# Moving the last rows' output projection out of attention into the following feed-forward, whose router runs in two passes

## The chip, the cores and the metric

The kernel runs on one core of a Trainium2 chip. The metric is the time of one execution on the device, in microseconds (us). Before the change it is 1131.28 us, the median of three runs (1126.62, 1131.28, 1131.33). A further execution was profiled.

## The reference

One "macaron" layer on 2048 tokens of width 128: half a mixture-of-experts feed-forward, attention, half a feed-forward again, with the same weights in both.

```python
def layernorm(x): return (x - mean(x)) / sqrt(var(x) + 1e-5)       # over the 128 channels

def attn(x, wq, wk, wv, wo_w, wo_b):                                # 16 heads of width 8
    Q = rope(x @ wq.T); K = rope(x @ wk.T); V = x @ wv.T
    out = softmax(Q K^T / sqrt(8)) V                                # per head, 2048 x 2048 scores
    return out @ wo_w.T + wo_b

def ffn(h, router_w, router_b, w1, b1, w2, b2):                     # 16 experts, the 4 best of each token
    probs = softmax(h @ router_w + router_b)
    topw, topi = top_k(probs, 4); topw = topw / sum(topw)
    c = zeros; c[token, topi] = topw                                # combine weights, 2048 x 16
    return sum_e (gelu(h @ w1[e] + b1[e]) @ w2[e] + b2[e]) * c[:, e] # w1: 128 x 256, w2: 256 x 128

x = x + 0.5 * ffn(layernorm(x))
x = x + attn(layernorm(x))
x = x + 0.5 * ffn(layernorm(x))
```

## The kernel before

The kernel is written engine by engine: each phase is a block in which every engine has its own program in a fixed order, and semaphores carry the dependences. There is no planner; the order in the source is the order on the engine. Three blocks follow each other, `f1_` (first feed-forward), `at_` (attention) and `f2_` (second feed-forward, the same function `ffn_phase` with `first=False`). The next block's instructions start when all engines have left the one before.

The 2048 tokens are 16 tiles of 128, and 4 blocks (`NB`) of 4 tiles (`TPB`). `x_tok` keeps the residual stream with tokens on the partitions, `mv` mean and variance of each token, `rstd` the inverse deviation.

*Attention.* It runs 16 groups: 4 blocks of 512 queries by 4 groups of 4 heads (`NG`). In each group TensorE makes scores (L1137) and the product with the values (L1147), ScalarE the exponentials (L960), and VectorE the row maxima of the group after it (L976). The sums of a finished group lie in the bank `acc`. ScalarE copies them (`copy_acc`, L891), TensorE transposes them (L1130), and VectorE divides by the denominators into `o_all` (`normalize`, L994), which lies in the memory of `hT`. When all four head groups of a block of queries are in, TensorE transposes its output rows (`transpose_o`), VectorE copies them, TensorE multiplies by `wo` (`project_out`, L1283), and VectorE adds bias `wob` (L1015) and projection (L1017) to `x_tok` and takes the statistics (L87, L90): `finish_block`, L1008. In the last group, number 15, there are no maxima left to take; at its steps 5, 8 and 11 VectorE finishes blocks 0, 1 and 2. Behind the group come `normalize` and `finish_block` of block 3 (L1079, L1080), which close the phase.

*Front of a feed-forward.* VectorE takes the variance of all 16 tiles (L109), ScalarE the root (L95), VectorE the inverse with one Newton step (L101 to L105) and the normalised rows of each block (L114). TensorE transposes each block (L123). ScalarE copies it as the rounded high part `hh` (L339), VectorE subtracts to get the low part `hl` (L420). TensorE makes router logits from both (L540, L541), ScalarE copies them with the bias (L334), and TensorE turns them back to tokens (L546). On all 16 tiles at once VectorE sums the halves (L425), takes the maxima (L427), subtracts the largest (L430), picks the four best with ties resolved (L432 to L443), multiplies the exponentials that ScalarE makes (L347), normalises them, and writes the combine weights `c2` (L450 to L454). TensorE transposes `c2` (L610), ScalarE copies it (L363, L364), and TensorE spreads one expert's weights over the partitions (`spread`, L597). POOL clears `c2` and sets `first_e` at the start of each feed-forward (L270, L271).

*Loop.* For each block of tokens 32 units (16 experts by 2 halves): TensorE makes the middle layer (3 products, L590), ScalarE the Gelu (L358), VectorE multiplies by the spread weights (L469, the gate), ScalarE copies the high part (L371), VectorE makes the low part (L480), and TensorE multiplies by the second weights (3 products, L638). The first ten units take the spread weights from TensorE, later ones from DRAM (L257), where SP has stored them.

## Time and profile before

| | |
|---|---|
| three runs | 1126.62, 1131.28, 1131.33 us |
| profiled execution | 1124.49 us |
| span, first to last instruction | 1122.4 us |
| TensorE matmuls (PE) busy | 1078.7 us, 96% |
| VectorE (DVE) busy | 1005.0 us, 90% |
| ScalarE (ACT) busy | 925.9 us, 82% |
| GpSimd (POOL) busy | 51.3 us, 5% |
| mean granted clock of TensorE | 0.979 |

The page's rows on 40 slices give, for each 28 us slice, the busy share of an engine in tenths. PEclk is the granted clock of TensorE, where 9 is 90% of full speed (2.4 GHz) or more. A share of busy time is a mean over stages: the seam between attention and the second feed-forward fills only one of these slices.

### The profile page before, as it was taken

How to read it: one execution, taken by the hardware profiler on the slowest of the kernel's cores; microseconds unless marked ns; L12 is line 12 of the kernel's file. 1: busy time of each engine (PE TensorE's matmuls, PEld its weight loads, DVE VectorE, ACT ScalarE, POOL GpSimd, SP SyncE). 2: the span in 40 equal slices, each digit the busy share in tenths (PEclk: the TensorE clock that was granted, in tenths of full speed). 3: DMA queues.
4: the chain of work that ended last, by engine and by line, in shares of the span. 5: the costliest groups of instructions: out<-in, count | busy, mean ns of one | idle time of the engine just before them, and what ended most of it. 6: DMA issues, size and time to landing. Idle time of an engine off the chain costs nothing. (4 is left out here: it accounts for less than half of the span.)

```text
span 1122.4 us, 22884 instructions
## 1 busy us (share of the span) xinstructions
PE 1078.7 (96%) x8243; PEld 599.4 (53%) x8243; DVE 1005.0 (90%) x1383; ACT 925.9 (82%) x1661; POOL 51.3 (5%) x39
## 2 busy tenths in 40 slices
PE   8899999989999999999999999999999959999998
PEld 4687777755344344433443444334434437787876
DVE  6799899979999999999999999999993277988987
ACT  5888888832699999999999999999998837888886
POOL 4200000025100000000000000000000000000000
PEclk9999999989899999999999999999999968999999
DMA  8132232556100000000000000000000001323321
GB/s 214 43 95 89 90 93 84 176 175 245 39 11 2 11 11 11 1 11 11 11 1 11 11 11 1 11 11 1 2 1 1 1 0 62 95 98 99 94 97 54
DMA packets 38046, 58.51 MB, mean 52 GB/s; under 512 B 3808, under 2 KB 13152, under 8 KB 37920
## 3 DMA queue, kind: packets, MB, share of 16 engines
q1 hardware_dynamic: 37040, 56.05, 16.0%
q8 instruction: 59, 0.97, 0.4%
q0 software_dynamic: 240, 0.79, 0.2%
q10 hardware_dynamic: 672, 0.42, 0.1%
q14 instruction: 35, 0.29, 0.1%
HBM read 49.64 MB, written 9.70 MB: 53 GB/s over the span
## 5 line engine op out<-in xcount | busy, mean ns | idle before, releaser
L976 DVE TENSOR_REDUCE at_mpart<-at_ring_ps 128x2 f32<-128x1024 f32 x512 | 582.4, 1215 | 6.7 <-PE at_ring_ps L1113 5.2
L960 ACT ACTIVATE stage<-at_st_ps 128x512 f32<-128x512 f32 x1024 | 546.2, 597 | 41.5 <-PE at_st_ps L1137 25.3
L1137 PE MATMUL at_st_ps<-qm,kr 32*128 32x512 f32 x1024 | 325.2, 496 | 0.3 <-ACT qm L889 0.3
L1147 PE MATMUL at_acc_ps<-stage,at_v 128*9 128x256 f32 x4096 | 318.0, 383 | 6.9 <-ACT at_acc_s L894 6.9
L1137 PEld LDWEIGHTS at_st_ps<-qm,kr 32*128 32x128 f32 x1024 | 159.4, 182 | 210.4 <-ACT stage L960 145.6
L1113 PE MATMUL at_ring_ps<-kr,qm 32*128 32x512 f32 x1024 | 256.5, 497 | 1.3 <-DVE at_mpart L976 1.3
L358 ACT ACTIVATE f_g<-f_mid_ps,b 128x512 f32<-128x512 f32 x256 | 176.6, 691 | 58.4 <-PE f_mid_ps L590 58.2
L469 DVE TENSOR_TENSOR f_gc<-f_g,f_c_all 128x512 f32<-128x512 f32 x236 | 163.2, 692 | 30.6 <-ACT f_g L358 15.2
L480 DVE TENSOR_TENSOR f_gl<-f_gc,f_gh 128x512 fp32r<-128x512 f32 x256 | 176.8, 690 | 0.4
L371 ACT CAST f_gh<-f_gc 128x512 fp32r<-128x512 f32 x256 | 156.3, 610 | 1.2 <-DVE f_gc L469 1.2
L1147 PEld LDWEIGHTS at_acc_ps<-stage,at_v 128*9 128x9 f32 x4096 | 61.4, 88 | 133.4 <-issue 69.2
L638 PE MATMUL f_acc_ps<-f_gh,w2h 128*128 128x512 f32 x256 | 102.7, 401 | 1.3 <-DVE f_gl L480 1.3
L590 PE MATMUL f_mid_ps<-f_hh,w1h 128*128 (+1 forms) x256 | 103.4, 404 | 0.0
L1113 PEld LDWEIGHTS at_ring_ps<-kr,qm 32*128 32x128 f32 x1024 | 94.6, 182 | 14.9 <-DVE at_mpart L976 10.7
L590 PE MATMUL f_mid_ps<-f_hl,w1h 128*128 (+1 forms) x256 | 102.2, 399 | 0.0
L638 PE MATMUL f_acc_ps<-f_gl,w2h 128*128 128x512 f32 x256 | 101.5, 397 | 0.0
L638 PE MATMUL f_acc_ps<-f_gh,w2l 128*128 128x512 f32 x256 | 101.3, 396 | 0.0
L590 PE MATMUL f_mid_ps<-f_hh,w1l 128*128 (+1 forms) x256 | 101.2, 395 | 0.0
L638 PEld LDWEIGHTS f_acc_ps<-f_gh,w2h 128*128 128x128 f32 x256 | 48.1, 188 | 17.0 <-DVE f_gl L480 5.7
L590 PEld LDWEIGHTS f_mid_ps<-f_hh,w1l 128*128 128x128 f32 x256 | 48.7, 190 | 11.9
L590 PEld LDWEIGHTS f_mid_ps<-f_hh,w1h 128*128 128x128 f32 x256 | 48.8, 191 | 11.6
L590 PEld LDWEIGHTS f_mid_ps<-f_hl,w1h 128*128 128x128 f32 x256 | 48.7, 190 | 11.5
(164 smaller groups left out, 574.9 us busy)
## 6 DMA issues: line engine op xcount, KB each, us to landing
f_c_all<-c_scratch SPq DMA_DIRECT2D x118, 256.0 KB, 3.1
stage<-in_w SPq DMA_DIRECT2D x8, 512.0 KB, 8.3
kr<-k_scratch SPq DMA_DIRECT2D x16, 256.0 KB, 4.6
qm<-q_scratch SPq DMA_DIRECT2D x16, 256.0 KB, 2.6
stage<-in_rope SPq DMA_DIRECT2D x4, 512.0 KB, 7.1
k_scratch<-stage SPq DMA_DIRECT2D x6, 256.0 KB, 2.9
q_scratch<-at_by_gpsimd_hi SPq DMA_DIRECT2D x6, 256.0 KB, 2.7
x_tok<-in_x SPq DMA_DIRECT2D x4, 256.0 KB, 6.1
```

Of the source, the lines that this page charges most:

```text
L358: nc.scalar.activation(g[:, u % 2, :], mid[:, u % 4, :], ACT.Gelu, bias=b1[:, u % UNITS:u % UNITS + 1]).then_inc(s_gelu, 1)
L371: nc.scalar.copy(gh[:, u % 4, :], gc[:, u % 4, :]).then_inc(s_ghi, 1)
L469: nc.vector.tensor_tensor(gc[:, u % 4, :], g[:, u % 2, :], spread_c, ALU.mult).then_inc(s_gc, 1)
L480: nc.vector.tensor_tensor(gl[:, u % 4, :], gc[:, u % 4, :], f32(gh[:, u % 4, :]), ALU.subtract).then_inc(s_glo, 1)
L590: mm = nc.tensor.matmul(mid[:, u % 4, :], wp[:, w], hp[:, ts], start=(n == 0), stop=(n == 2))
L638: mm = nc.tensor.matmul(acc[:], wp[:, w], gp[:, u % 4, :], start=False, stop=(u == UNITS - 1 and n == 2))
L960: nc.scalar.activation(probs[:, 2 * (T % DEEP) + head // 2, head % 2 * BLK:(head % 2 + 1) * BLK], st_ps[:, n % SCORES, :], ACT.Exp, scale= ...
L976: nc.vector.tensor_reduce(part[:, 2 * pair:2 * pair + 2, t, c], ring[:, bank], AX_X, ALU.max).then_inc(s_red, 1)
L1113: mm = nc.tensor.matmul(ring[:, bank, n, :], qm[g][rows, t * P:(t + 1) * P], kr[rows, g, c * BLK:(c + 1) * BLK], start=True, stop=True)
L1137: nc.tensor.matmul(st_ps[:, n % SCORES, :], kr[rows, g, s * P:(s + 1) * P], qm[g][rows, :], start=True, stop=True).then_inc(s_st, 1)
L1147: mm = nc.tensor.matmul(acc[QUAD * h:QUAD * h + VW, at:at + HALF], v[:, s, g * HG + h, :], probs[:, 2 * ((G * STEPS + s) % DEEP) + h // 2, ...
```

## The change

- The last group of attention no longer ends with the output of the last block. ScalarE copies the sums of group 15 into `last_acc`, a piece of `stage` that the exponentials don't use (`hand_over`).
- Instead VectorE, behind its last `finish_block(2)`, computes the inverse deviation of the first 12 tiles by itself: a guess from the bits of the variance and three Newton passes. It normalises blocks 0 to 2 into `o_all` and adds the bias `wob` to the rows of block 3.
- The second feed-forward starts with the transposes of `last_acc`. Blocks 0 and 1 are transposed for the router straight from `o_all`, then the output rows of block 3. The logits of block 0 come before the projection, block 2 behind it. VectorE adds the projection, takes the statistics and normalises block 3 while the router works on the other blocks.
- The router of the second feed-forward takes two passes: tiles 0 to 11 (`choose(0)`, `chosen(0)`, `weigh(0)`), and tiles 12 to 15. `choose(1)` stands between `chosen(0)` and `weigh(0)`.
- `c2`, `first_e`, `wo` and `wob` live through the whole kernel, so POOL clears `c2` and sets `first_e` in the first feed-forward alone.
- The first feed-forward keeps its order.

The diff, cut to its core:

```diff
@@ -191,6 +193,11 @@
...
+            s_at, s_rd, s_o = sem("acc_transposed"), sem("rden"), sem("o")
+            s_ot, s_oc, s_pr = sem("oT"), sem("oT_copied"), sem("projected")
+        LAST = NB - 1
+        PARTS = (slice(0, NT),) if first else (slice(0, LAST * TPB), slice(LAST * TPB, NT))
+        PART_OF_BLOCK = [0] * NB if first else [0] * LAST + [1]
...
@@ -266,10 +273,7 @@
...
-            else:
-                nc.gpsimd.memset(c2[:], 0.0).then_inc(s_init, 1)
-            nc.gpsimd.memset(first_e[:], 1.0).then_inc(s_init, 1)
-            if first:
+                nc.gpsimd.memset(first_e[:], 1.0).then_inc(s_init, 1)
...
@@ -310,9 +314,10 @@
...
-            act.wait_ge(s_var, 1)
-            deviation(nc, ln, slice(0, NT), s_sqrt)
-            if first:
+            if first:
+                act.wait_ge(s_var, 1)
+                deviation(nc, ln, slice(0, NT), s_sqrt)
...
@@ -334,17 +339,37 @@
...
+            def copy_h_high(b):
...
+            def exponential(part):
+                act.wait_ge(s_lm, part + 1)
+                nc.scalar.activation(ex[:, PARTS[part], :], ct[:, PARTS[part], :], ACT.Exp).then_inc(s_ex, 1)
+            if first:
+                for b in range(NB):
+                    copy_h_high(b)
+                    if b:
+                        copy_logits(b - 1)
+                copy_logits(NB - 1)
...
+                exponential(0)
+            else:
+                copy_h_high(0)
+                copy_h_high(1)
+                act.wait_ge(s_ot, 1)
+                nc.scalar.copy(oT, mid[:, LAST, :]).then_inc(s_oc, 1)
+                copy_h_high(2)
+                for b in range(LAST):
+                    copy_logits(b)
+                act.wait_ge(s_var, 1)
+                deviation(nc, ln, PARTS[1], s_sqrt)
+                exponential(0)
+                copy_h_high(LAST)
+                copy_logits(LAST)
+                exponential(1)
...
@@ -408,50 +433,102 @@
...
+            def h_low(b):
...
+            def normalize_heads():
+                dve.wait_ge(s_at, 1)
+                m4 = aux[:].rearrange("p (t h r) -> p t h r", t=TPB, r=QUAD)
+                ch.link(nc.vector.reciprocal(rden[:], m4[:, :, :, DK]))
+                out = o_all[:, PARTS[1], (NG - 1) * HG * DK:].rearrange("p t (h d) -> p t h d", d=DK)
+                nc.vector.tensor_tensor(out, m4[:, :, :, 0:DK], rden[:].unsqueeze(3).to_broadcast([P, TPB, HG, DK]),
+                                        ALU.mult).then_inc(s_o, 1)
+            def add_attention():
+                dve.wait_ge(s_pr, 1)
+                xs = x_tok[:, PARTS[1], :]
+                ch.link(nc.vector.tensor_tensor(xs, xs, aux[:].rearrange("p (t d) -> p t d", d=DIM), ALU.add))
+                block_stats(nc, ch, x_tok, st, mv, LAST)
+                variance(nc, mv, ln, PARTS[1], s_var)
+            if first:
+                variance(nc, mv, ln, PARTS[0], s_var)
+                dve.wait_ge(s_sqrt, 1)
+                inverse_deviation(nc, ch, ln, rstd, PARTS[0])
+                normalize_block(nc, x_tok, mv, rstd, h_tok, 0, s_h)
+                for b in range(NB):
+                    if b + 1 < NB:
+                        normalize_block(nc, x_tok, mv, rstd, h_tok, b + 1, s_h)
+                    h_low(b)
+                dve.wait_ge(s_init, 2)
+                ch.link(nc.vector.memset(first_e[:, :, 0:1], 0.0))
+            else:
+                normalize_heads()
+                h_low(0)
+                h_low(1)
+                h_low(2)
+                add_attention()
+                dve.wait_ge(s_sqrt, 1)
+                inverse_deviation(nc, ch, ln, rstd, PARTS[1])
+                normalize_block(nc, x_tok, mv, rstd, h_tok, LAST, s_h)
...
+            def choose(part):
+                ts = PARTS[part]
+                n = ts.stop - ts.start
+                dve.wait_ge(s_lg, part + 1)
+                ch.link(nc.vector.tensor_reduce(lg[:, ts, :], acc[:, ts.start * 2 * E:ts.stop * 2 * E].rearrange(
+                    "p (t s e) -> p t e s", s=2, e=E), AX_X, ALU.add))
+                for t in range(ts.start, ts.stop):
+                    last = nc.vector.max(top8[:, t, :], lg[:, t, :])
+                ch.link(last)
+                nc.vector.tensor_tensor(ct[:, ts, :], lg[:, ts, :], top8[:, ts, 0:1].to_broadcast([P, n, E]),
+                                        ALU.subtract).then_inc(s_lm, 1)
+            def chosen(part):
+                ts = PARTS[part]
+                n = ts.stop - ts.start
+                thr = top8[:, ts, TOPK - 1:TOPK].to_broadcast([P, n, E])
+                nc.vector.tensor_tensor(gt[:, ts, :], lg[:, ts, :], thr, ALU.is_gt)
+                ch.link(nc.vector.tensor_tensor(eq[:, ts, :], lg[:, ts, :], thr, ALU.is_equal))
+                nc.vector.tensor_tensor_scan(cs[:, ts, :].rearrange(flat), first_e[:, ts, :].rearrange(flat),
+                                             eq[:, ts, :].rearrange(flat), 0.0, ALU.mult, ALU.add)
+                ch.link(nc.vector.tensor_reduce(tot[:, ts], gt[:, ts, :], AX_X, ALU.add))
+                ch.link(nc.vector.scalar_tensor_tensor(out=lg[:, ts, :], in0=cs[:, ts, :], scalar=-float(TOPK),
+                                                       in1=tot[:, ts].unsqueeze(2).to_broadcast([P, n, E]),
+                                                       op0=ALU.add, op1=ALU.add))
+                ch.link(nc.vector.scalar_tensor_tensor(out=eq[:, ts, :], in0=lg[:, ts, :], scalar=0.0, in1=eq[:, ts, :],
+                                                       op0=ALU.is_le, op1=ALU.mult))
+                ch.link(nc.vector.tensor_tensor(gt[:, ts, :], gt[:, ts, :], eq[:, ts, :], ALU.add))
+                dve.wait_ge(s_ex, part + 1)
+                ch.link(nc.vector.tensor_tensor(ex[:, ts, :], ex[:, ts, :], gt[:, ts, :], ALU.mult))
+                ch.link(nc.vector.tensor_reduce(tot[:, ts], ex[:, ts, :], AX_X, ALU.add))
+                ch.link(nc.vector.reciprocal(rtot[:, ts], tot[:, ts]))
+            def weigh(part):
+                ts = PARTS[part]
+                n = ts.stop - ts.start
+                cw, c_hi, c_lo = c2[:, ts, 2 * E:3 * E], c2[:, ts, 0:E], c2[:, ts, E:2 * E]
+                ch.link(nc.vector.scalar_tensor_tensor(out=cw, in0=ex[:, ts, :], scalar=0.5,
+                                                       in1=rtot[:, ts].unsqueeze(2).to_broadcast([P, n, E]),
+                                                       op0=ALU.mult, op1=ALU.mult))
+                ch.link(nc.vector.tensor_copy(c_hi.bitcast(F32R), cw))
+                nc.vector.tensor_tensor(c_lo.bitcast(F32R), cw, c_hi, ALU.subtract).then_inc(s_c2, 1)
+            choose(0)
+            chosen(0)
+            if not first:
+                h_low(LAST)
+                choose(1)
+            weigh(0)
+            if not first:
+                chosen(1)
+                weigh(1)
...
@@ -529,8 +606,9 @@
...
-                pe.wait_ge(s_h, b + 1)
-                transpose_block(nc, mid[:, b, :], h_tok, b, ident, s_tp)
+                if first or b == LAST:
+                    pe.wait_ge(s_h, b + 1 if first else 1)
+                transpose_block(nc, mid[:, b, :], h_tok if first or b == LAST else o_all, b, ident, s_tp)
...
@@ -545,21 +623,40 @@
...
+                if (b + 1) * TPB in (part.stop for part in PARTS):
...
+            if first:
+                transpose_h(0)
+                transpose_h(1)
...
+                for b in range(NB):
+                    logits(b)
+                    if b + 2 < NB:
+                        transpose_h(b + 2)
+                    if b:
+                        logits_to_tokens(b - 1)
+                logits_to_tokens(NB - 1)
+            else:
+                for t in range(TPB):
+                    mm = nc.tensor.transpose(aux[:, t * P:(t + 1) * P], last_acc[:, t * P:(t + 1) * P], ident[:])
+                mm.then_inc(s_at, 1)
+                transpose_h(0)
+                transpose_h(1)
+                pe.wait_ge(s_o, 1)
+                transpose_block(nc, mid[:, LAST, :], o_all, LAST, ident, s_ot)
+                logits(0)
+                pe.wait_ge(s_oc, 1)
+                for t in range(TPB):
+                    mm = nc.tensor.matmul(aux[:, t * P:(t + 1) * P], oT[:, t * P:(t + 1) * P], wo[:], start=True, stop=True)
+                mm.then_inc(s_pr, 1)
+                transpose_h(2)
+                logits(1)
+                logits_to_tokens(0)
+                logits(2)
+                logits_to_tokens(1)
+                logits_to_tokens(2)
...
@@ -599,13 +696,18 @@
...
+            if not first:
+                transpose_h(LAST)
+                logits(LAST)
+                logits_to_tokens(LAST)
+                pe.wait_ge(s_lm, 2)
...
-            pe.wait_ge(s_c2, 1)
...
+                pe.wait_ge(s_c2, PART_OF_BLOCK[b] + 1)
...
@@ -675,6 +778,12 @@
...
+def hand_over(stage):
+    kept = stage[:, 2 * E * INNER - 2 * BLK:]
+    return kept[:, 0:BLK], kept[:, BLK:]
...
@@ -782,7 +892,7 @@
...
-        s_ot, s_oc, s_pr = sem("oT"), sem("oT_copied"), sem("projected")
+        s_ot, s_oc, s_pr, s_hn = sem("oT"), sem("oT_copied"), sem("projected"), sem("h_for_feed_forward")
...
@@ -891,7 +1001,7 @@
...
-                nc.scalar.copy(acc_s[:], acc[:]).then_inc(s_accs, 1)
+                nc.scalar.copy(acc_s[:] if G < NGR - 1 else last_acc, acc[:]).then_inc(s_accs, 1)
...
@@ -1075,9 +1185,26 @@
...
+            def inverse_deviation_by_vector():
+                tiles = slice(0, (NB - 1) * TPB)
+                var, guess, square = (ln[:, i, tiles] for i in range(3))
+                I32 = mybir.dt.int32
+                ch.link(nc.vector.tensor_scalar(var, mv[:, tiles, 1], EPS, None, ALU.add))
+                ch.link(nc.vector.tensor_scalar(square.bitcast(I32), var.bitcast(I32), 1, None, ALU.logical_shift_right))
+                ch.link(nc.vector.tensor_scalar(guess.bitcast(I32), square.bitcast(I32), -1.0, float(0x5f3759df),
+                                                ALU.mult, ALU.add))
+                for n in range(NEWTON):
+                    ch.link(nc.vector.tensor_tensor(square, guess, guess, ALU.mult))
+                    ch.link(nc.vector.tensor_tensor(square, square, var, ALU.mult))
+                    ch.link(nc.vector.tensor_scalar(square, square, -0.5, 1.5, ALU.mult, ALU.add))
+                    ch.link(nc.vector.tensor_tensor(rstd[:, tiles] if n == NEWTON - 1 else guess, square, guess, ALU.mult))
...
-            normalize(NGR - 1, NG - 1, NB - 1)
-            finish_block(NB - 1)
+            inverse_deviation_by_vector()
+            for b in range(NB - 1):
+                normalize_block(nc, x_tok, mv, rstd, o_all, b, s_hn)
+            xs = x_tok[:, (NB - 1) * TPB:, :]
+            nc.vector.tensor_tensor(xs, xs, wob[:].unsqueeze(1).to_broadcast([P, TPB, DIM]), ALU.add).then_inc(s_hn, 1)
...
@@ -1288,10 +1415,6 @@
...
-            pe.wait_ge(s_o, NGR - 1)
-            transpose_acc(NGR - 1, LAST_ACC)
-            transpose_o(NB - 1)
-            project_out(NB - 1)
...
```

## Rows read from the trace of the kernel before

**Rows 1.** The page: busy time of each engine; granted clock of TensorE in 40 slices
```profile
PE 1078.7 (96%) x8243; PEld 599.4 (53%) x8243; DVE 1005.0 (90%) x1383; ACT 925.9 (82%) x1661; POOL 51.3 (5%) x39
...
PEclk9999999989899999999999999999999968999999
```

**Rows 2.** Timeline, TensorE, 893 to 942: start, us, operation, count, idle before and releaser
```profile
897.14 0.63 PE L1130 MATMUL at_ring_ps<-ident,at_acc_s 128*128 128x128 f32 x4 [1.03 <-ACT at_acc_s L894]
...
900.40 2.08 PE L1283 MATMUL at_ring_ps<-at_wo,at_oT 128*128 128x128 f32 x8 [0.78 <-DVE at_oT L1011]
909.51 2.14 PE L123 MATMUL f_mid_ps<-ident,f_gc 128*128 128x128 f32 x8 [7.04 <-DVE f_gc L114]
912.03 0.79 PE L540 MATMUL f_cb_ps<-f_hh,rw 128*128 128x512 f32 x1 [0.38 <-DVE f_hl L420]
...
920.53 0.63 PE L590 MATMUL f_mid_ps<-f_hh,w1h 128*128 128x512 f32 x1
```

**Rows 3.** Timeline, ScalarE, 893 to 942
```profile
896.42 0.57 ACT L894 COPY at_acc_s<-at_acc_ps 128x512 f32<-128x512 f32 x1
...
921.81 0.42 ACT L347 ACTIVATE f_ex<-f_ct 128x256 f32<-128x256 f32 x1 [1.83 <-DVE f_ct L430]
922.24 1.28 ACT L358 ACT_TABLE_LOAD   x1
923.53 1.27 ACT L358 ACTIVATE f_g<-f_mid_ps,b 128x512 f32<-128x512 f32 x2
```

**Rows 4.** Chain of waits in order of time, 830 to 945: start, us, what
```profile
929.75 0.81 PE f_cb_ps L597
...
930.64 0.70 DVE f_gc L469
...
944.51 0.70 PE f_mid_ps L590 x3
```

**Rows 5.** Timeline, VectorE, 893 to 942
```profile
897.87 0.26 DVE L999 RECIPROCAL at_rden<-at_ring_ps 128x16 f32<-128x16 f32 x1 [9.76 <-PE at_ring_ps L1130]
...
905.14 1.79 DVE L109 TENSOR_SCALAR ln<-mv 128x16 f32<-128x16 f32 x1 [0.56 <-PEq L738]
...
908.34 2.14 DVE L114 TENSOR_SCALAR f_gc<-x_tok,mv,rstd 128x128 f32<-128x128 f32 x8
911.28 0.69 DVE L420 TENSOR_TENSOR f_hl<-f_mid_ps,f_hh 128x512 fp32r<-128x512 f32 x1 [0.80 <-ACT f_hh L339]
...
919.99 1.32 DVE L427 MAX8 f_top<-f_lg 128x8 f32<-128x16 f32 x16
921.35 0.42 DVE L430 TENSOR_TENSOR f_ct<-f_lg,f_top 128x256 f32<-128x256 f32 x1
...
925.80 0.25 DVE L447 RECIPROCAL f_rtot<-f_tot 128x16 f32<-128x16 f32 x1
```

**Rows 6.** Timeline, VectorE, first feed-forward, 10 to 24
```profile
11.63 0.17 DVE L109 TENSOR_SCALAR ln<-mv 128x16 f32<-128x16 f32 x1
...
12.37 0.17 DVE L102 TENSOR_TENSOR ln<-ln 128x16 f32<-128x16 f32 x1
```

**Rows 7.** Windows: us, busy time per engine, granted clock PEclk, DMA share, GB/s
```profile
898.60:909.50 10.90, 3.09 (x12) 2.39 (x12) 7.13 (x22) 0.21 (x1) 2.08 (x2) 0.50 0.00 0
909.50:915.60 6.10, 5.71 (x20) 3.98 (x20) 5.01 (x15) 2.98 (x5) 0.00 (x0) 0.50 0.00 0
...
919.10:922.40 3.30, 3.30 (x9) 2.62 (x9) 3.06 (x20) 1.45 (x3) 0.00 (x0) 0.50 0.00 0
...
927.30:932.60 5.30, 4.82 (x19) 4.06 (x20) 1.88 (x4) 3.52 (x6) 0.00 (x0) 0.50 0.07 17
```

**Rows 8.** The same at the first phase boundary
```profile
229.80:236.30 6.50, 6.06 (x7) 2.52 (x8) 4.08 (x10) 0.82 (x2) 1.21 (x2) 0.50 0.00 1
```

**Rows 9.** Timeline, ScalarE, first feed-forward, 20 to 70
```profile
33.61 1.28 ACT L358 ACT_TABLE_LOAD   x1
```

**Rows 10.** Timeline, TensorE, first feed-forward, 0 to 70
```profile
37.44 0.50 PE L597 MATMUL f_cb_ps<-f_c2T,onehot 128*128 128x512 f32 x1 [2.10 <-ACT f_c2T L364]
```

65 lines of the change are left out of this document (9 added, 56 removed).

## The prediction

> **What bounds the kernel now.** I read the page first (engine shares, the clock row), then the timelines of the busy engines from 886 to 942 us, the chain of waits in order of time, and busy time by window for the clock. TensorE is busy for 96% of the span; the clock row has one dip outside the first part of the kernel, in the slices from about 898 to 926 us [rows 1]. There TensorE waits for a serial piece of work between two dense ones, the seam of attention and second feed-forward. TensorE ends its last values product at 896.11 (1.03 of idle time before 897.14) and ScalarE copies it out until 896.99 [rows 2, 3]. Then come transpose, normalise, transpose, copy, project, add, statistics; behind the phase boundary VectorE's variance starts at 905.14. The chain of waits runs from it through router and combine weights to the first gated product at 930.64, which frees the steady loop [rows 4]. There TensorE sets the pace: three products take 0.70 [rows 4], so the six of a unit 1.40. A microsecond taken between 896.99 and 930.64 (33.65 us in all) is one taken from the end, as long as the loop behind keeps its pace. VectorE meanwhile sits idle for 9.76 us ahead of 897.87 [rows 5].
>
> **The base of the sum.** Durations come from the profiled execution: 1124.49 us, span 1122.4. The other times are 1126.62, 1131.28, 1131.33, median 1131.28. I work out the difference on the profiled one and subtract it from the median. The scatter, some 0.5%, is as large as the effect, and the range has to hold it. A measurement of this kernel can tell about 0.5%, or 5.66 us, from no change.
>
> **Part 1, work put into the last attention group.** VectorE gets 15 small chained operations on 128x12 (three to form the guess, three Newton passes of four), 12 row normalisations and one 128x512 addition. In the first feed-forward a chained operation of this size takes 0.17 and the next starts 0.21 later [rows 6]: 15 x 0.21 = 3.15. Eight normalisations take 2.14 [rows 5], so twelve 3.2. The addition is 0.69, as the 512-column subtraction [rows 5]. Begun after 888.11 (897.87 less 9.76) this ends at 895.2. The phase can't end before ScalarE's copy at 896.99, so it costs nothing, with 1.8 us of cover. The shift and the integer multiply have no row. Bounds: 0.17 each, or 0.69 as a 512-column operation; the second adds 1.5 us for three and still ends at 896.7. Without the cover it would be paid one for one.
>
> **Part 2, the boundary comes earlier.** Transposes of accumulator and output rows, projection and statistics of the last block leave the attention phase. Its last work becomes ScalarE's copy at 896.99. From last to first work across a boundary it took 0.51 here (904.59 to 905.10) and 0.32 at the first one (229.92 to 230.24). I take 897.45: 7.7 us before 905.14. POOL's memset of the combine table goes too. It ran from 905.10 for 1.80 us, and beside it VectorE's variance on 128x16 took 1.79 [rows 5]; the same line took 0.17 with an idle POOL [rows 6]. That is 1.6 us off the path, included below by taking 0.17.
>
> **Part 3, the new front, step by step.** TensorE's clock matters. It fell to the low level (1.2 GHz) at about 898.5, after stops of 1.0 and 0.7 us, and low stretches ended after 6.1, 3.3, 5.3 and 6.5 us of work with few gaps [rows 7, 8]. The new order stops from 896.11 to 897.45 and then works almost without a gap. I take a fall at 898.5 as now, and a return 5.3 us (the mean) after 897.45, at 902.8.
> - Accumulator transposes 0.66 to 898.15. Reciprocal 0.26, multiply 0.29 and handoffs to 898.8. TensorE is meanwhile in the transposes of blocks 0 and 1, whose rows lie ready. Four take 1.07 at the low level (eight took 2.14) [rows 2]: blocks 0, 1 and the output rows end at 899.2, 900.25 and 901.3.
> - Logits of block 0, a pair of products, 1.22 at the low level (0.79 [rows 2] and 0.43), to 902.55; the copy of the transposed output (0.6) lies beside it. The projection took 2.08 low [rows 2] and 1.16 full (its three other calls): 1.25 mostly full, to 903.8.
> - Block 2's transposes stand behind it in TensorE's queue, and VectorE has that block's low part queued ahead of the addition of the projection. So transposes 0.6, ScalarE's high copy 0.6 and VectorE's low part 0.7 [rows 5] come first, to 905.75.
> - Addition 0.72, statistics 0.91 and 0.42, variance 0.19: 2.24, to 908.0. The square root waits on ScalarE behind the logits of block 2, done about 907.6. With it 0.25, inverse 1.13, four normalisations 1.13: 910.5.
> - First pass of the router, 12 tiles. An operation on 256 elements took 0.42, on 16 elements 0.17 [rows 5, 6]: 1.04 ns an element, 0.067 less for 192. Reduce 0.60, 12 maxima 1.03 (16 took 1.32 [rows 5]), subtraction 0.35: 912.5. From the end of the subtraction to that of the reciprocal it took 4.28 on 16 tiles (921.77 to 926.05) [rows 5]; less 8 x 0.067 and 0.13 for the scan, 3.6: 916.1.
> - Only then does VectorE take the last block's low part, 0.72, to 916.8. TensorE has stood still since about 911, so I take the low level. Logits 1.26, copy 0.71, transposes to tokens 0.49: 919.3. VectorE waits 2.5 us for it, with the weights of the 12 tiles queued behind the wait. Second pass on 4 tiles: reduce, four maxima, subtraction, 0.97: 920.25.
> - ScalarE: exponential 0.25; then the Gelu table, two Gelus and two copies ahead of the first product that spreads a weight. Before, the table and Gelus lay under VectorE's chain (ScalarE was done at 924.8 and waited until 928.5). Now they end last. The first feed-forward shows this order: load at 33.61, product at 37.44 [rows 9, 10], 3.83: 924.3. VectorE's weights for 12 tiles and its second pass take 1.06+2.28+0.66 = 4.0, to 924.25, just under it. Product to gate 0.89 as now (929.75 to 930.64) [rows 4]: 925.2.
>
> 930.64 - 925.2 = 5.4 us. In short, 7.7 and 1.6 us are won, and 3.9 come back: the projection ahead of the statistics within the same phase, the second router pass, and ScalarE's table and Gelus on the path.
>
> Weighed against a rule: the page "ScalarE: Activation LUTs" of the Trainium skill, section "What ACT_TABLE_LOAD costs", gives some 1.28 us for the load and 1.38 us of drain on top for every switch of set; by it the sum would be 1.4 us smaller, an estimate from that page. The row shows 1.28 at 922.24 and the Gelu at 923.53, right behind [rows 3]; on the drain the trace disagrees.
>
> **Part 4, the loop behind the gate.** The clock returns 2.9 us after the spreading product now (929.75 to 932.6). In the new order the gap between the weight transposes and that product is about 0.9 instead of 0.4 us, so it may be later. Bounds: at once, which gives 1.3 us back; or 6.5 us after the product, 3.6 us more of low level, in which a unit takes six times 0.43 (920.53 [rows 2] to 920.96), 2.56, instead of 1.40: 1.6 us lost. I take 0.3 lost, nearest to the row of now. The three extra waits of TensorE in the first feed-forward are already met and cost a few hundredths. Loads, stores and SP's queue are unchanged.
>
> Sum: 5.4 - 0.3 = 5.1 us. 1124.49 - 5.1 = 1119.4 on the profiled execution; 1131.28 - 5.1 = 1126.2.
>
> **Rivals.**
> - *The clock stays low over the whole front.* For it: a low stretch lasted from 898.6 to 915.6, and 6.5 us passed at the first boundary before the return [rows 7, 8]. Against: those 17 us had 7 without any work. The projection takes 0.8 more and block 2's steps 0.7 more: gate at 926.7, gain 3.9 - 0.3 = 3.6, time 1127.7. Chance 0.18.
> - *The clock doesn't fall at the boundary.* The stop is 1.3 us in one piece, not two. At the full level the output transposes end at 899.8, block 0's logits at 900.8 (behind its low part), the projection at 901.95 instead of 903.8: gain 5.1 + 1.9 = 7.0, time 1124.3. Against: it fell after gaps of this size [rows 2, 7]. 0.14.
> - *Extra table loads.* ScalarE's order is now root, exponential, Identity copy of the last logits, exponential, Gelu. If the Identity needs another table than the exponential, two more loads of 1.28 [rows 3] stand on the path: gain 5.1 - 2.6 = 2.5, time 1128.8. For it: no row shows Identity straight behind an exponential. Against: behind the root it came without a load. 0.08.
> - *A dearer switch to Gelu.* If the engine needs as long again as the load when it comes straight from work, 1.3 us more: gain 3.8, time 1127.5. Against: exponential, load and Gelu followed each other at 921.81, 922.24 and 923.53 [rows 3]. 0.03. It is the drain of the page named above in the Trainium skill.
> - *Slower: a long low stretch in the steady loop.* If the weak start (a few transposes, a gap) lets the low level last 17 us behind the gate, as after 898.6, instead of 2, TensorE has 15 us more in which it loses 1.16 of every 2.56 us, 6.8 us: 1131.28 - 5.1 + 6.8 = 1133.0. It decides from 11.3 us of extra low level. For it: such a stretch is in the trace [rows 7]. Against: none had more than 6.5 us of dense work. 0.05.
> - That the change doesn't do what it says needs the boundary to stay where it is: only VectorE's new work running past 897.0 could hold it, and that is bounded in part 1.
>
> **How the numbers follow.** The forecast, gains of 4.4 to 6.2, has 0.52; the rest as given. Faster by over 0.5% needs a gain over 5.66: the second rival and, with the scatter, about half of the forecast, 0.14 + 0.27 = 0.41. Slower by over 0.5%: 0.02 from the slow rival and 0.02 of scatter. Within: 0.55. The range: gains from 2.5 to 7.0 give 1124.3 to 1128.8. The executions of the kernel before lie from 7 under the median to level with it, so it reaches 5 further down and 2.5 further up: 1119 to 1131.3.
>
> **What would show it.** The second phase starts at about 897.4 and VectorE's normalisations end near 895. Variance takes 0.17. VectorE waits some 2.5 us ahead of the second pass. ScalarE's Gelu load stands right in front of the first Gelu, and the spreading product 3.8 us behind its start; the gate is 27.8 us after the phase start, against 25.5 now. It is wrong if the granted clock stays low past 904 (gain under 4), if the phase has a third table load, if the boundary comes past 898, or if units behind the gate stay over 1.4 us for more than some 5 us.

## The result and the profile after

Nine executions of each kernel, taken in turn: 1120.32 us median with the change (1117.70 to 1121.81), 1127.91 us without (1123.79 to 1131.33). The medians differ by 7.6 us. The ratio with which the kernels are compared is 0.9937, 95% interval 0.9924 to 0.9951: 0.63% faster, or 7.1 us. The profiled execution took 1120.32 us with a span of 1118.4. The forecast was 1126.2 (1119.0 to 1131.3), a gain of 5.1 us, with the larger chance on a change within 0.5%. The time lies in the range, but the range was so wide that the 1127.91 us of the kernel without the change lies in it too. The gain is 2 us larger than forecast, and what TensorE's clock did is the second rival's case, given 0.14.

From the page of the changed kernel, busy time of the engines and the granted clock in 40 slices; where [rows 1] has a 6 and an 8 at the seam there are two 8s now:

```profile
PE 1077.3 (96%) x8243; PEld 598.7 (54%) x8243; DVE 1006.7 (90%) x1411; ACT 927.1 (83%) x1663; POOL 49.2 (4%) x37
...
PEclk9899999999899999999999999999999988999999
```

TensorE's timeline of the seam in the changed kernel (start, us, operation, idle before and releaser), against [rows 2, 10]:

```profile
900.81 0.63 PE L643 MATMUL f_aux_ps<-ident,stage 128*128 128x128 f32 x4 [1.19 <-PEq L847]
901.28 1.50 PE L123 MATMUL f_mid_ps<-ident,hT 128*128 128x128 f32 x12
903.28 0.50 PE L618 MATMUL f_cb_ps<-f_hh,rw 128*128 128x512 f32 x1 [0.51 <-DVE f_hl L439]
...
903.85 1.05 PE L652 MATMUL f_aux_ps<-wo,stage 128*128 128x128 f32 x8
...
911.26 0.66 PE L123 MATMUL f_mid_ps<-ident,f_gc 128*128 128x128 f32 x4
917.49 0.80 PE L618 MATMUL f_cb_ps<-f_hh,rw 128*128 128x512 f32 x1 [5.57 <-DVE f_hl L439]
...
925.28 0.79 PE L694 MATMUL f_cb_ps<-f_c2T,onehot 128*128 128x512 f32 x1 [1.09 <-ACT f_c2T L389]
...
926.58 0.77 PE L694 MATMUL f_cb_ps<-f_c2T,onehot 128*128 128x512 f32 x1
```

The accumulator transposes now open the second feed-forward, and twelve more transposes follow in 1.50. The projection takes 1.05 where it took 2.08 in [rows 2]: the clock is full. The last block's logits start only after a stop of 5.57, released by VectorE's low part, and by then the clock is low (0.80 instead of 0.50).

VectorE's timeline of the changed kernel, against [rows 5, 6]:

```profile
894.56 0.17 DVE L1200 TENSOR_TENSOR rstd<-ln 128x12 f32<-128x12 f32 x1
894.76 3.17 DVE L114 TENSOR_SCALAR hT<-x_tok,mv,rstd 128x128 f32<-128x128 f32 x12
897.85 0.69 DVE L1207 TENSOR_TENSOR x_tok<-x_tok,wob 128x512 f32<-128x512 f32 x1
...
908.64 0.17 DVE L109 TENSOR_SCALAR ln<-mv 128x4 f32<-128x4 f32 x1
...
916.74 0.69 DVE L439 TENSOR_TENSOR f_hl<-f_mid_ps,f_hh 128x512 fp32r<-128x512 f32 x1
920.15 0.29 DVE L484 TENSOR_REDUCE f_lg<-f_acc_ps 128x64 f32<-128x128 f32 x1 [2.72 <-PE f_acc_ps L624]
...
926.16 1.28 DVE L546 TENSOR_TENSOR f_gc<-f_g,f_cb_ps 128x512 f32<-128x512 f32 x2 [1.11 <-PE f_cb_ps L694]
```

The new work of attention ends at 898.54, 2 us ahead of the end of ScalarE's copy (900.51). The variance is back at 0.17. VectorE stands still for 2.72 ahead of the second pass. The gate is at 926.16.

ScalarE's timeline of the changed kernel, against [rows 3, 9]:

```profile
899.94 0.57 ACT L1004 COPY stage<-at_acc_ps 128x512 f32<-128x512 f32 x1
...
921.17 0.26 ACT L348 ACTIVATE f_ex<-f_ct 128x64 f32<-128x64 f32 x1 [1.75 <-DVE f_ct L489]
921.45 1.28 ACT L383 ACT_TABLE_LOAD   x1
922.75 1.27 ACT L383 ACTIVATE f_g<-f_mid_ps,b 128x512 f32<-128x512 f32 x2
```

Busy time and clock by window in the changed kernel (us, busy time of PE, PEld, DVE, ACT, POOL, granted clock, DMA share, GB/s), against [rows 7]:

```profile
862.50:866.00 3.50, 3.50 (x23) 1.26 (x22) 0.55 (x2) 1.64 (x5) 0.00 (x0) 0.52 0.00 0
...
900.80:911.90 11.10, 9.31 (x59) 6.99 (x59) 7.15 (x28) 5.46 (x9) 0.00 (x0) 1.00 0.00 0
913.90:930.80 16.90, 9.32 (x31) 7.15 (x32) 10.98 (x36) 9.71 (x17) 0.00 (x0) 0.50 0.03 7
```

**Where the time came from.** Four marks cut each profile into stages: ScalarE's first exponential, the end of its last copy in attention, the gate (VectorE's first gated product of the second feed-forward) and the end of the span. The seam is copy to gate, the loop is gate to end. All times are in us, worked out from the trace.

| profile | attention | seam | loop | seam + loop |
|---|---|---|---|---|
| before | 608.2 | 33.65 | 191.78 | 225.43 |
| before, second profile | 609.7 | 32.56 | 191.77 | 224.33 |
| after | 611.1 | 25.65 | 192.20 | 217.85 |
| after, second profile | 615.9 | 25.65 | 191.76 | 217.42 |

Seam and loop together fall from 224.9 to 217.6 in the mean: 7.2 us, close to the 7.1 of the ratio. The spans of the first profile of before and the first of after differ by 4.0 only, because in the latter attention took 2.8 us longer and the part ahead of it 0.7. Over nine executions each this doesn't show: the ratio gives as much as seam and loop alone.

### The profile page after: what moved, and what is told of

Read it like the earlier page. It is cut to its first block and busy times, and to the rows that moved or that the text cites. A ratio compares the mean times of both kernels' runs of the same rounds, so it can differ in the third digit from the quotient of the medians.

```text
span 1118.4 us, 22910 instructions
## 1 busy us (share of the span) xinstructions
PE 1077.3 (96%) x8243; PEld 598.7 (54%) x8243; DVE 1006.7 (90%) x1411; ACT 927.1 (83%) x1663; POOL 49.2 (4%) x37
```

## Experiments

Each ran on a chip together with runs of the kernel before. Ratios are to that kernel, with the 95% interval. These are wide (0.0011 to 0.0033 each way), so the stage times of the profiles decide most questions.

**One router pass again.** The changed kernel, with the router of all 16 tiles behind the last block's logits. VectorE then also takes the last block's low part as soon as ScalarE has its high part.

```diff
-        PARTS = (slice(0, NT),) if first else (slice(0, LAST * TPB), slice(LAST * TPB, NT))
-        PART_OF_BLOCK = [0] * NB if first else [0] * LAST + [1]
+        PARTS = (slice(0, NT),)
+        PART_OF_BLOCK = [0] * NB
+        LATE = slice(LAST * TPB, NT)
 ...
+            if not first:
+                h_low(LAST)
             choose(0)
             chosen(0)
-            if not first:
-                h_low(LAST)
-                choose(1)
             weigh(0)
-            if not first:
-                chosen(1)
-                weigh(1)
 ...
```

> The changed kernel with one change: the second feed-forward's router takes all 16 tiles in one pass again, behind the last block's logits. In the changed kernel it takes 25.65 us from the end of ScalarE's last copy in attention (900.51) to the gate (926.16). Theory (the early boundary carries the gain, the two passes almost nothing): the last block's logits are in at about 915.2 instead of 920.1, the whole router then takes 11.5 us to the gate as in the kernel before (919.17 to 930.64), so the gate comes at 926.4 to 926.8, 0.3 to 0.6 us later; ratio to the kernel before about 0.994. Rival (the second pass is what makes it fast, because 12 tiles' work lies beside the projection): the gate comes 3 us later, ratio about 0.9965.

Seam 26.24, loop 191.77; 1120.43 us, ratio 0.9948 (0.9920 to 0.9977). VectorE and then TensorE in its profile:

```profile
915.18 0.69 DVE L484 TENSOR_REDUCE f_lg<-f_acc_ps 128x256 f32<-128x512 f32 x1 [2.02 <-PE f_acc_ps L620]
...
926.63 1.29 DVE L542 TENSOR_TENSOR f_gc<-f_g,f_cb_ps 128x512 f32<-128x512 f32 x2 [3.41 <-PE f_cb_ps L690]
```
```profile
914.71 0.43 PE L620 MATMUL f_acc_ps<-ident,hT 32*128 32x32 f32 x4 [0.77 <-ACT hT L340]
923.37 1.94 PE L708 MATMUL f_cb_ps<-ident,c 128*128 128x128 f32 x8 [8.22 <-DVE c L521]
```

The logits of all tiles are in at 915.2, and the gate follows 11.45 later. So the theory holds: as the change has them, the two passes are worth 0.6 us in the seam, and seam and loop together (218.0) are within 0.6 of the changed kernel. Nearly all of the gain comes without them. But this is not what a second pass can give: the changed kernel holds the last block's low part back behind the first pass, and this version doesn't. Against the experiment with the early low part (below), which has two passes as well, one pass costs 2.65 in the seam (26.24 against 23.59) and 2.2 in seam and loop.

**ScalarE's order.** In the second feed-forward ScalarE copies the first block's weights ahead of its second Gelu.

```diff
             gelu(0, 0)
-            gelu(0, 1)
-            copy_c2T(0)
-            copy_c2T(1)
+            if first:
+                gelu(0, 1)
+                copy_c2T(0)
+                copy_c2T(1)
+            else:
+                copy_c2T(0)
+                gelu(0, 1)
+                copy_c2T(1)
```

> The changed kernel with ScalarE's second Gelu moved behind the first copy of the transposed combine weights, in the second feed-forward alone. Theory (ScalarE's table, Gelus and copies end last ahead of the first spreading product, VectorE's second pass just under it): the product starts 0.6 us earlier (Gelu table start to product 3.2 instead of 3.83), the gate 0.6 us earlier, copy end to gate 25.0. Rival (VectorE's second pass or TensorE is what ends last): gate unchanged at 25.65 within 0.1.

Seam 25.04, as the theory had it; but the loop took 192.75; 1119.43 us, ratio 0.9933 (0.9904 to 0.9962). ScalarE, then TensorE:

```profile
925.03 0.69 ACT L383 ACTIVATE f_g<-f_mid_ps,b 128x512 f32<-128x512 f32 x1
925.75 0.58 ACT L388 COPY hT<-f_cb_ps 16x512 f32<-16x512 f32 x1
926.35 0.58 ACT L389 CAST f_c2T<-f_cb_ps 128x512 fp32r<-128x512 f32 x1
```
```profile
925.19 0.79 PE L699 MATMUL f_cb_ps<-f_c2T,onehot 128*128 128x512 f32 x1 [0.51 <-ACT f_c2T L389]
925.78 1.05 PE L717 MATMUL f_acc_ps<-ident,c 128*128 128x128 f32 x4
926.99 0.79 PE L699 MATMUL f_cb_ps<-f_c2T,onehot 128*128 128x512 f32 x1 [0.15 <-ACT f_c2T L389]
```

So ScalarE did end last ahead of the gate. The second copy now stands behind the second Gelu, and the second spreading product follows the gate by 0.92 instead of 0.42; TensorE's queue behind it shifts with it. The 0.6 won at the gate is given back in the first units of the loop (0.55). The gate isn't the right finish line for this edit.

**The last block's low part earlier.** VectorE takes it ahead of `chosen(0)`, and ScalarE makes the high part that it needs ahead of the first exponential.

```diff
-                exponential(0)
                 copy_h_high(LAST)
+                exponential(0)
 ...
             choose(0)
-            chosen(0)
             if not first:
                 h_low(LAST)
+            chosen(0)
+            if not first:
                 choose(1)
```

> The changed kernel with VectorE's low part of the last block moved ahead of chosen(0), and ScalarE's high copy of it ahead of the first exponential. Theory (VectorE's queue order holds back the last block: its low part stands 3.7 us behind the high copy, and VectorE then waits 2.7 us): logits of the last block start at about 913.9 instead of 917.49, VectorE no longer waits ahead of the second pass, ScalarE's second exponential comes 1.9 us earlier, the gate 1.5 to 1.9 us earlier (copy end to gate 23.8 to 24.2), ratio to the kernel before about 0.9922. Rival (the 4.0 us of VectorE's weights and second pass take over as the bound, or the idle time only moves): under 0.5 us.

Seam 23.59, loop 192.26; 1117.74 us, ratio 0.9920 (0.9894 to 0.9946). VectorE:

```profile
920.29 0.69 DVE L439 TENSOR_TENSOR f_hl<-f_mid_ps,f_hh 128x512 fp32r<-128x512 f32 x1 [0.65 <-ACT f_hh L344]
...
924.61 0.29 DVE L484 TENSOR_REDUCE f_lg<-f_acc_ps 128x64 f32<-128x128 f32 x1
```

The second pass starts without any idle time before it, where the changed kernel has 2.72; the price is 0.65 ahead of the low part. 2.06 us reach the gate and stay behind it, where the loop takes 192.26 against 192.20. The stop that the prediction named is removed by moving one instruction.

**TensorE kept busy.** 42 products of 512 columns into the free bank `aux`, in the changed kernel.

```diff
                 transpose_h(LAST)
+                keep_busy(24)
                 logits(LAST)
+                keep_busy(3)
                 logits_to_tokens(LAST)
+                keep_busy(9)
                 pe.wait_ge(s_lm, 2)
 ...
                 if b in (1, 2):
+                    if b == 1 and not first:
+                        keep_busy(6)
                     pe.wait_ge(s_c2T, b)
```

> The changed kernel with 42 additional 512-column products of TensorE into an unused bank, put where it stands still between the transposes of the last block (911.9) and the first spreading product (24, 3, 9 and 6 of them). Theory (the low clock from 913.9 to 930.8 costs time in the last block's logits, the spreading product and above all the first units of the loop): granted clock 1.00 throughout, logits 0.5 us and spreading 0.3 us shorter, and the 5.5 us of the loop at the low level worth 1.5 to 2.4: together 2.3 to 3.2 us, ratio about 0.991. Rival (ScalarE and VectorE set the pace there anyway, TensorE's low clock is hidden): under 0.7 us, ratio 0.993 or more; or the added products delay the logits and it is slower.

Seam 24.68, loop 191.84; 1117.88 us, ratio 0.9914 (0.9881 to 0.9946), too wide to tell it from the changed kernel. TensorE:

```profile
907.82 5.75 PE L699 MATMUL f_aux_ps<-w1h 128*128 128x512 f32 x24
913.64 0.50 PE L618 MATMUL f_cb_ps<-f_hh,rw 128*128 128x512 f32 x1
...
920.74 0.50 PE L694 MATMUL f_cb_ps<-f_c2T,onehot 128*128 128x512 f32 x1 [0.57 <-ACT f_c2T L389]
...
923.99 0.51 PE L743 MATMUL f_acc_ps<-f_c2T,b2h 128*128 128x512 f32 x1 [0.40 <-ACT f_c2T L389]
...
928.22 0.50 PE L749 MATMUL f_acc_ps<-f_gh,w2h 128*128 128x512 f32 x1 [0.46 <-DVE f_gl L557]
```

The clock stays full. Logits and spreading product take 0.50 instead of 0.80, and the seam shrinks by 1.0. But the loop gains only 0.4, not the 1.5 to 2.4 expected: together 1.3 us against the first profile of after and 0.9 against the second, about half of the theory or less. At the full level TensorE now waits in the loop's first units, 0.40 for ScalarE's copy of the weights and 0.46 for VectorE's low part, so a part of a low clock there is covered.

**A longer stop at the boundary.** The changed kernel, with five chained additions of VectorE that TensorE's first transposes wait for.

```diff
+                for _ in range(5):
+                    ch.link(nc.vector.tensor_tensor(h_tok[:, 0:TPB, :], x_tok[:, 0:TPB, :], x_tok[:, 0:TPB, :], ALU.add))
+                dve.sem_inc(s_stall, 1)
                 normalize_heads()
 ...
+                pe.wait_ge(s_stall, 1)
```

> The changed kernel with five chained 128x512 additions of VectorE at the start of the second feed-forward, which TensorE's first transposes wait for: the boundary's stop of TensorE grows from 1.2 to about 4.8 us. The additions themselves take 5 x 0.71 = 3.6 us. Theory (whether the clock falls at the boundary decides the size of the gain; the prediction took a fall, the changed kernel had none): the clock falls, and the stretch from the first accumulator transpose to the gate, 25.35 us in the changed kernel, becomes 27.2 to 28.5, so the kernel is 5.5 to 6.8 us slower than the changed one. Rival (the front is bound by the handoffs of ScalarE and VectorE, the clock hardly matters): the stretch stays within 0.7 us of 25.35 and only the 3.6 us are lost.

1124.39 us, ratio 0.9998 (0.9972 to 1.0024). TensorE's timeline and the windows:

```profile
901.64 1.12 PE L648 MATMUL f_aux_ps<-ident,stage 128*128 128x128 f32 x4 [4.90 <-DVEq L471]
902.55 2.77 PE L123 MATMUL f_mid_ps<-ident,hT 128*128 128x128 f32 x12
905.01 0.79 PE L622 MATMUL f_cb_ps<-f_hh,rw 128*128 128x512 f32 x1
```
```profile
899.10:905.90 6.80, 4.26 (x18) 3.77 (x18) 4.26 (x8) 1.72 (x3) 0.00 (x0) 0.50 0.00 0
906.10:911.00 4.90, 3.71 (x29) 2.76 (x28) 2.65 (x11) 2.41 (x4) 0.00 (x0) 1.00 0.00 0
```

After a stop of 4.90 the clock is low, as the theory had it, until 906. From first transpose to gate it is 901.64 to 928.41, 26.77 instead of 25.35: 1.4 us. That lies between theory (1.85 at the least) and rival (0.7 at the most), nearer to the theory. All of it lies ahead of the end of the projection (901.64 to 907.15, 5.51 instead of 4.10); from there to the gate both kernels take 21.26. The row of twelve transposes shows why it is less: they start at 902.55 and the next operation at 905.01, 0.82 for four at the low level. The prediction had taken 1.07.

**POOL's memset moved out of the kernel before.** `c2` and `first_e` live through the whole kernel; nothing else is changed.

```diff
             if first:
                 nc.gpsimd.memset(c2[:], 0.0).then_inc(s_init, 1)
                 nc.gpsimd.memset(f32(onehot[:]), 0.0).then_inc(s_onehot, 1)
-            else:
-                nc.gpsimd.memset(c2[:], 0.0).then_inc(s_init, 1)
-            nc.gpsimd.memset(first_e[:], 1.0).then_inc(s_init, 1)
-            if first:
+                nc.gpsimd.memset(first_e[:], 1.0).then_inc(s_init, 1)
 ...
```

> The kernel before with the combine table and the scan's mask living through the whole kernel, so that POOL clears and sets them only in the first feed-forward. Theory (POOL's memset held VectorE's variance for 1.6 us at the head of the chain): the variance takes 0.17 instead of 1.79 us and everything behind comes 1.6 us earlier, ratio 0.9986. Rival (the long variance is a start-up effect of the phase, not POOL's): still about 1.8 us, ratio 1.000.

Seam 30.57, loop 191.78; 1125.28 us, ratio 1.0004 (0.9982 to 1.0026), too wide to show 1.6 us. VectorE, then TensorE:

```profile
905.63 0.17 DVE L109 TENSOR_SCALAR ln<-mv 128x16 f32<-128x16 f32 x1 [0.56 <-PEq L735]
```
```profile
900.36 0.66 PE L123 MATMUL at_ring_ps<-ident,hT 128*128 128x128 f32 x4 [0.75 <-DVE hT L1000]
901.80 1.16 PE L1280 MATMUL at_ring_ps<-at_wo,at_oT 128*128 128x128 f32 x8 [0.78 <-DVE at_oT L1008]
```

The variance falls from 1.79 to 0.17 once POOL is idle: the theory holds in the trace. In the Trainium skill, "SBUF — State Buffer", section "Who interferes with whom", has a tensor_scalar in its two-port mode and a GpSimd operation exclude each other for a whole instruction; the trace agrees, with 1.79 from 905.14 beside a memset of 1.80 that began at 905.10 [rows 5]. Which mode the tensor_scalar was in no row shows. Against the first profile of before the seam shrank by 3.1, more than that. The other 1.4 are two rows of attention's tail, transposes 0.66 and projection 1.16 instead of 1.10 and 2.08: here the clock did not fall at this place. Against the second profile of before (below), where it didn't either, the seam shrank by 2.0.

**The kernel before with TensorE kept busy.**

```diff
+            keep_busy(4)
             transpose_acc(NGR - 1, LAST_ACC)
+            keep_busy(3)
             transpose_o(NB - 1)
+            keep_busy(3)
             project_out(NB - 1)
+            keep_busy(13)
 ...
+            if not first:
+                stay_busy(19)
             transpose_h(0)
 ...
+            else:
+                stay_busy(28)
             pe.wait_ge(s_c2, 1)
```

> The kernel before with additional products of TensorE (4, 3, 3, 13 in the tail of attention, 19 at the start of the second feed-forward, 28 ahead of the combine weights' transposes) that fill its idle time of the seam. Theory (part of the change's gain is the clock that stays full over the front): granted clock 1.00 from 896 to 940, and the stretch from the last copy to the gate shrinks from 33.65 to about 30; with the loop's first units 4 to 5 us in all, ratio 0.996. Rival (the chain through ScalarE and VectorE is the bound and the clock hidden): under 1.5 us.

Seam 31.58, loop 191.81; 1125.13 us, ratio 0.9988 (0.9973 to 1.0003). The clock stayed full from 898 to 946. The seam is 2.1 shorter than in the first profile of before and 1.0 shorter than in the second, and the loop is as long as with a low clock for 2 us behind the gate. The added products also hold the boundary back by about 0.6 (VectorE's last statistics end at 908.10, the next phase starts at 909.24, 1.14 instead of 0.51). So the seam at the full level is about 31.0. Against the changed kernel kept busy (24.68) it is 6.3 us longer: this much of the gain has nothing to do with the clock. The theory's 4 to 5 us missed: seam and loop together gave 2.0 against the first profile of before and 0.9 against the second, about the size of the rival's 1.5.

**Both reorderings and the added products.** 8, 3, 14 and 5 of them.

> The changed kernel with the edits of the second, third and fourth experiment together (second Gelu behind the first copy of weights, last block's low part ahead of chosen(0), 30 additional products where TensorE stands still). Theory (each removes a different wait on the same path): gains of 0.6, 1.7 and 2.7 add up to about 4.5 to 5 us, ratio to the kernel before about 0.989. Rival (VectorE's 4.0 us behind the second exponential bound it once ScalarE and the clock are out of the way): 3 us at most, ratio 0.991.

1117.69 us, ratio 0.9930 (0.9904 to 0.9956). The profiled execution took 1130.66 us, with a low clock from 272.9 to 303.7, ahead of attention's first exponential, so its total says nothing here. Its seam was 22.72 and its loop 192.44, together 215.2: 2.5 less than in the changed kernel. The expected sum of 4.5 to 5 us missed, and the rival's "3 us at most" fits. The sum held 2.7 for the added products, which the fourth experiment had expected and which measured 0.9 to 1.3, and 0.6 for ScalarE's order, which the loop gives back. The clock also fell for 3.4 us inside the seam, in spite of the products. The version is taken up again below.

**The kernel before again.**

> The kernel before, unchanged, for a second profile. Two of its profiles' relatives (the memset moved; added products) reached the second phase 1.4 us sooner because TensorE's clock had not fallen in the tail of attention. Theory (the place where the clock falls differs from execution to execution): copy end to gate between 32.2 and 33.7 us, with no fixed place of the low stretches; ratio 1.000. Rival (the fall at 898.5 belongs to this order of work): 33.65 within 0.2 and the fall at the same place.

1126.06 us, ratio 1.0001 (0.9990 to 1.0012). Seam 32.56, inside the theory's range. Windows:

```profile
896.00:907.90 11.90, 5.49 (x58) 2.85 (x50) 4.96 (x14) 3.91 (x7) 1.22 (x1) 1.00 0.00 0
908.30:917.90 9.60, 6.43 (x24) 4.48 (x24) 7.33 (x25) 3.74 (x7) 0.46 (x2) 0.50 0.00 0
```

Here the clock fell at 908, behind the boundary (copy end 899.94), not 1.5 us behind the copy as in the profile that the prediction read. Of three profiles of this order of work, only that one has the early fall.

**The changed kernel again.**

> The changed kernel, unchanged, for a second profile. Its first profile had a low clock for 3.4 us from 862.5 in the last attention group, and attention took 2.8 us longer than in the kernel before; the same was in three of its relatives and missing in two. Theory (chance of the execution): copy end to gate 25.6 to 27.2 us, with a low stretch in the last attention group or not; ratio to the kernel before 0.9937 within 0.002. Rival (the change brings that stretch): it is there again at the same distance from the end of attention.

1118.81 us, ratio 0.9940 (0.9919 to 0.9961). Seam 25.65, loop 191.76 (low until 2.8 us behind the gate, against 4.7 in the first profile). Window of the last attention group:

```profile
862.20:878.80 16.60, 16.60 (x94) 6.10 (x86) 3.23 (x9) 8.00 (x16) 0.00 (x0) 0.50 0.00 1
```

The low stretch is there again, this time some 17 us long. A stretch that starts there (862 to 864) is in six of the ten profiles of kernels with the change and in none of the four without it. Attention's work up to this point is the same in both, and the ratio shows no loss beside seam and loop; but whether the change has a hand in it stays open.

**The two reorderings alone.**

> The changed kernel with two edits, the last block's low part ahead of chosen(0) and the second Gelu behind the first copy of weights, without added products. Theory (two waits in one row on the same path, so the gains add): copy end to gate 23.0 to 23.2 (23.59 less 0.5), ratio to the kernel before about 0.991 to 0.9915. Rival (VectorE's weights and second pass, 4.0 us behind its last maximum, now end last): 23.6, no gain over the first of the two alone.

1115.73 us, ratio 0.9923 (0.9897 to 0.9949). Seam 23.01, loop 192.94. VectorE:

```profile
922.54 0.23 DVE L526 TENSOR_TENSOR c<-c 128x64 fp32r<-128x64 f32 x1
923.29 1.29 DVE L552 TENSOR_TENSOR f_gc<-f_g,f_cb_ps 128x512 f32<-128x512 f32 x2 [0.53 <-PE f_cb_ps L700]
```

The gate gains add up as expected, but seam and loop together (215.95) are no better than with the low part alone (215.85): ScalarE's reordering gives its 0.6 back here too. The ratio of 0.991 to 0.9915 did not come; its interval is too wide to say more.

**And with 30 added products.**

> The changed kernel with the two reorderings and 30 added products once more, beside the other three on one chip, since its first profile was a disturbed one. Theory: copy end to gate 22.5 to 22.8, loop behind it 191.8 as without a low stretch; ratio to the kernel before 0.990, 0.001 to 0.002 better than the reordering alone. Rival (with the reordering TensorE is hardly waited for, the added products bring nothing): equal to the reordering alone within 0.0005.

1116.21 us, ratio 0.9909 (0.9895 to 0.9922). Seam 21.96, loop 192.41. The seam is shorter than the theory's 22.5 to 22.8 and the loop longer than its 191.8 by 0.6, though the clock stayed full: that is the price of ScalarE's order. Seam and loop together are 214.4, 1.6 less than without the products, which is the theory's size. The executions don't confirm it: on the same chip the median without the products is 1115.73, with them 1116.21, and the two intervals overlap. That this version beats the changed kernel rests on the stages, 3.2 us less in one profile of it against two, and on medians of 1116.21 against 1118.81; their intervals, 0.9895 to 0.9922 and 0.9919 to 0.9961, overlap a little. The version with the low part early, the Gelus in their old order and the products was not run.

## Why the prediction held, and where it missed

The stages of the other profiles, in us (the last column is how long behind the gate the clock was still low; it was 2.1 and 2.8 in the two profiles of before, 4.7 and 2.8 in those of after):

| profile | attention | seam | loop | clock low behind the gate |
|---|---|---|---|---|
| one pass | 611.0 | 26.24 | 191.77 | 0.7 |
| ScalarE's order | 611.1 | 25.04 | 192.75 | 5.4 |
| early low part | 616.1 | 23.59 | 192.26 | 4.9 |
| changed, kept busy | 610.6 | 24.68 | 191.84 | none |
| long stop | 608.1 | 30.78 | 192.24 | 4.8 |
| before, memset moved | 608.2 | 30.57 | 191.78 | 1.6 |
| before, kept busy | 610.7 | 31.58 | 191.81 | none |
| both reorderings | 609.7 | 23.01 | 192.94 | 5.7 |
| both, kept busy | 610.9 | 21.96 | 192.41 | none |

- *Part 1* held. VectorE's 15 operations have steps of 0.21, the integer ones 0.17 like the rest, the 12 normalisations take 3.17. They end 1.97 us ahead of the copy's end; predicted 1.8.
- *Part 2* held but for a little. From ScalarE's last copy (900.51) to the first transpose (900.81) it is 0.30, not 0.46. The memset's 1.6 us was shown by its own experiment.
- *Part 3* missed in the term of TensorE's clock. Counted from the copy's end, the projection was predicted to end at 6.8; it ended at 4.4 (904.91 in the chain). Behind it nearly every step is on time: from there to the variance's end 4.2 predicted, 3.9 measured; first pass 2.0 and 3.6 predicted, 1.9 and 3.6 measured; end of the second pass's subtraction to gate 4.95 predicted, 5.0 measured; projection to gate 21.4 predicted, 21.3 measured. So of the miss at the gate, 28.2 predicted and 25.65 measured, all but 0.15 lies ahead of the projection's end: 0.16 at the boundary, 2.25 between the first transpose and the projection's end (6.35 predicted, 4.10 measured). Two things are wrong in the 6.35. The clock was taken to fall at 898.5 because it fell there in the one profile; in the two profiles of the changed kernel it stayed full until 13 us and 8 us behind the copy, and in the seven others with the early boundary (all but the longer stop's) it fell 8 us behind the copy at the soonest, or not at all in the seam. And four transposes at the low level were read as 1.07 out of a row of eight in 2.14 [rows 2]; in that row the second four waited for VectorE's next rows [rows 5], and back to back they take 0.82. The longer stop tells the two apart: with the fall forced, the stretch took 5.51. The fall that didn't come is thus worth 1.4 of the 2.25, and 0.84 is low-level work that was taken too long, 0.75 of it the twelve transposes (3.21 against 2.46).
- The same early fall sat in the seam of before: 33.65 there, 32.56 in the second profile. The prediction's base carried about 1 us that two of the three profiles of this order don't have.
- *Part 4*, 0.3 lost: 0.4 in the first profile (low until 4.7 us behind the gate), nothing in the second (2.8 us). Over the profiles with ScalarE's old order, up to 2.8 us of low clock behind the gate cost nothing, and 4.7 to 4.9 us cost 0.4 to 0.5. The bound of 1.6 lost for 3.6 us more was too wide.
- *Rivals.* The full clock at the boundary is what happened. That its gain of 7.0 meets the measured 7.1 is partly luck: it put the gate 26.3 us behind the copy, 0.65 more than measured, while its base of 33.65 was 1.1 longer than the seam of the second profile. "It fell after gaps of this size" was one observation, and the chance of 0.14 was too little. There was no extra table load (two in the phase, as before) and no dearer switch: exponential, load, Gelu at 921.17, 921.45, 922.75. The argument against the rival of the long low stretch was "none had more than 6.5 us of dense work"; the second profile of after has 16.6 us low with TensorE busy for all of it, only elsewhere.
- *The signs.* The boundary did come past 898, at 900.8, which the prediction had named as a sign of being wrong. It is none here: everything up to the copy came 3.5 us later in this execution, and behind the copy the boundary is early as forecast. VectorE's wait ahead of the second pass was forecast at 2.5 and is 2.72; from ScalarE's Gelu load to the spreading product 3.8 were forecast and 3.83 measured.
- *The base.* The median of three, 1131.28, was high: nine runs gave 1127.91, thirty-five on another occasion 1126.34. About 3.4 of the 5.9 us between forecast and measurement come from there. The range held because it was widened for it; a gain of nothing would have lain in it as well.
- *Which side of 0.5%.* 0.55 stood on "within"; it came out at 0.63%, its interval from 0.49 to 0.76.

## What to carry to other kernels

Where one phase ends in a serial chain of one block while the next phase's work on the others needs nothing of it, move the chain's tail across the boundary: here that, with a memset out of VectorE's way (1.6 us of it), gave 7 us. A second pass of the router added 0.6 while one subtraction stood in the wrong place, and 2.65 once it was moved. So read each engine's queue for what stands ahead of the instruction that the others wait for; that one move gave 2 us more. Judge an edit by what the following loop shows, not by the first instruction released, and don't build a term of the sum on the place at which the clock fell in one profile.

## What the runs showed of the hardware

TensorE's granted clock isn't a property of the program alone. The same kernel had its low stretch from 898.5 in one profile and from 908 in the other. "TensorE: Matmul & The Clock Gate" in the Trainium skill, section "What's actually happening", calls the count of slow products at a kernel's start run-variable; the trace agrees, with the clock low from 38.4 to 41.8 in the first profile of before, and from 23.9 to 27.3 and 37.6 to 44.4 in the second. In attention's first group the clock was low for 7 us (291 to 298) in the first profile of before and for 10 (293.6 to 303.8) in the second. In the last group it was low for nothing in both of before, and for 3.4 and 17 us in the two of after, though TensorE was busy for 16.60 of the 16.6 us from 862.2. Attention took 608.2 us with the 7 and nothing, 609.7 with the 10 and nothing, 611.1 with the 10 and the 3.4, 615.9 with the 10 and the 17. So in these profiles its time grows with the low stretches, by as much as this change gives. VectorE's variance on 128x16 beside POOL's memset of 1.80 took 1.79 in both profiles of before, and 0.17 with the memset gone.
